# First cross-attention with its operands loaded in final layout and per batch, and feed-forward weights scaled on GpSimd a stage earlier

## What was changed

The load stage is gone: its work moves into the first attention's block. The block-diagonal keys and values and the mask come from memory in final layout, batch by batch; x is loaded in four parts. Statistics and roots of tiles 0 to 7 are taken before the steps, those of tiles 8 to 15 inside them, the root behind GpSimd's subtractions. The casts of constants move to the end of the steps. The integer weights of ffn1 are scaled in place by GpSimd within the steps of the second attention, and in ffn1 GpSimd clears only after the first four normalised tiles. SyncE lays keys as soon as the keys' space is cleared.

```diff
+def first_attention(nc, g, scale, gate, arrays):
...
+        AHEAD, FIRST_TILES = 5, 2 * TPB
+
+        def first_of(t):
+
+            return t // TPB + 1 if t < FIRST_TILES else 2 + t - FIRST_TILES + 1
...
+        @block.sync
+        def _(sp):
+            x_rows = arrays["x"].rearrange("(t p) d -> p t d", p=P)
+
+            def load_batch(b):
+                own = slice(b * TPB, (b + 1) * TPB)
+                sp.dma_start(k_bd[:, b, :, :], arrays["l0x_k"][:, b, :, :]).then_inc(k_loaded[b], 16)
+                sp.dma_start(mask[:, own, :], arrays["mask"][:, own, :]).then_inc(mask_loaded[b], 16)
+                sp.dma_start(v_bd[:, b, :, :, :], arrays["l0x_v"][:, b, :, :, :]).then_inc(v_loaded[b], 16)
+
+            def load_x(b):
+                own = slice(b * TPB, (b + 1) * TPB)
+                sp.dma_start(g.x[:, own, :], x_rows[:, own, :]).then_inc(x_loaded[b], 16)
+            load_x(0)
+            sp.dma_start(g.consts[:, :], arrays["consts"]).then_inc(consts_loaded, 16)
+            load_x(1)
+            load_batch(0)
+            for n, (group, *_rest) in STAY.items():
+                if group == "start":
+                    sp.dma_start(g.w[n], arrays[n]).then_inc(g.loaded[group], 16)
+            load_x(2)
+            load_x(3)
+            for b in range(1, BATCH):
+                load_batch(b)
+            sp.dma_start(pick_f[:, :], arrays["pick"]).then_inc(pick_loaded, 16)
+            sp.wait_ge(zeros_made, 3)
+            g.load_later(sp)
...
+                if k % TPB == 0 and j == 0:
+                    pe.wait_ge(k_loaded[k // TPB], 16)
...
+                    act.wait_ge(centred, first_of(k + 2))
...
+                if k == 0:
+                    act.wait_ge(g.loaded["start"], g.count["start"])
+                    nc.scalar.activation(g.tanh[:, :], w["gates"], ACT.Tanh).then_inc(g.gates_made, 1)
...
         @block.vector
         def _(dve):
+            def first_statistics(lo, hi):
+                for t in range(lo, hi):
+                    nc.vector.bn_stats(first_bn[:, t, :], g.x[:, t, :]).then_inc(first_bn_made, 1)
+                dve.wait_ge(first_bn_made, hi)
+                for t in range(lo, hi):
+                    nc.vector.bn_aggr(first_mv[:, t, :], first_bn[:, t, :]).then_inc(first_mv_made, 1)
+
+            def first_variance(lo, hi):
+                dve.wait_ge(first_mv_made, hi)
+                nc.vector.tensor_tensor(g.norm[:, lo:hi, :], first_mv[:, lo:hi, :], g.zero_eps[:, None, :].to_broadcast([P, hi - lo, 2]),
+                                        ALU.add).then_inc(first_var_made, 1)
+
+            def centre_of(lo, hi, made):
+                dve.wait_ge(first_rstd_made, made)
+                nc.vector.scalar_tensor_tensor(centre[:, lo:hi], g.norm[:, lo:hi, 0], -1.0, g.norm[:, lo:hi, 1],
+                                               ALU.mult, ALU.mult).then_inc(centred, 1)
...
             def step(k, s):
...
+                t = k + AHEAD
+                if FIRST_TILES <= t < TILES:
+                    if t % TPB == 0:
+                        dve.wait_ge(x_loaded[t // TPB], 16)
+                    first_statistics(t, t + 1)
+                    first_variance(t, t + 1)
+                if k == TILES:
+                    nc.vector.tensor_copy(g.ident_bf, g.ident)
+                    nc.vector.tensor_copy(g.ones_bf, g.ones)
+                    nc.vector.tensor_copy(g.in_front, g.in_front_f)
+                    dve.wait_ge(pick_loaded, 16)
+                    nc.vector.tensor_copy(g.pick, pick_f[0:3 * E2, :].rearrange("p (u m) -> p u m", m=P))
...
+                t = k + AHEAD
+                if FIRST_TILES <= t < TILES:
+                    centre_of(t, t + 1, first_of(t))
+
+            for b in range(2):
+                dve.wait_ge(x_loaded[b], 16)
+                first_statistics(b * TPB, (b + 1) * TPB)
+                if b == 0:
+                    dve.wait_ge(consts_loaded, 16)
+                first_variance(b * TPB, (b + 1) * TPB)
+                centre_of(b * TPB, (b + 1) * TPB, b + 1)
...
         @block.gpsimd
         def _(pool):
+            def root(lo, hi, made):
+                pool.wait_ge(first_var_made, made)
+                nc.gpsimd.tensor_tensor(g.norm[:, lo:hi, 1], g.norm[:, lo:hi, 1], g.minus_half.to_broadcast([P, hi - lo]),
+                                        ALU.pow).then_inc(first_rstd_made, 1)
...
+                t = k + AHEAD
+                if FIRST_TILES <= t < TILES:
+                    root(t, t + 1, first_of(t))
...
+            nc.gpsimd.memset(g.zero_rows[:, :], 0.0).then_inc(zeros_made, 1)
+            nc.gpsimd.memset(g.no_tokens[:, :, 0:D], 0.0).then_inc(zeros_made, 1)
+            nc.gpsimd.memset(g.no_tokens[:, :, D:], 1.0).then_inc(zeros_made, 1)
+            for b in range(2):
+                root(b * TPB, (b + 1) * TPB, b + 1)
...
     def lay_out(self, sp):
-        sp.wait_ge(self.cleared, 3)
+        sp.wait_ge(self.cleared, 1)
         sp.wait_ge(self.kv_kept, 1)
         for h in range(HEADS):
             own = slice(h * HDIM, (h + 1) * HDIM)
             sp.dma_start(self.k_bd[own, :, h, :], self.kv_t[own, 0, :].rearrange("p (b k) -> p b k", b=BATCH)).then_inc(self.made, 16)
+        sp.wait_ge(self.cleared, 3)
...
+        SCALE_AT = (4, 6, 8)
...
+                if scale_weights and k in SCALE_AT:
+                    scale_weights(pool, SCALE_AT.index(k))
...
-            pe.wait_ge(g.loaded[name], g.count[name])
-            pe.wait_ge(scaled, 3)
+            pe.wait_ge(g.ffn_scaled, 3)
...
-            dve.wait_ge(g.loaded[name], g.count[name])
-            for w, ints in zip((wg, wu, wd), integers):
-                nc.vector.tensor_scalar(w, ints, float(np.float32(1.0 / 127.0)), None, ALU.mult).then_inc(scaled, 1)
...
+            pool.wait_ge(xn_made, TPB)
             laid.clear_keys()
             laid.clear_values(pool)
...
+            def scale_weights(pool, i):
+
+                ints = w[("ffn1_wg", "ffn1_wu", "ffn1_wd")[i]]
+                pool.wait_ge(g.loaded["ffn1"], g.count["ffn1"])
+                nc.gpsimd.tensor_scalar(ints.bitcast(F32), ints, float(np.float32(1.0 / 127.0)), None, ALU.mult).then_inc(g.ffn_scaled, 1)
...
+    l0x_k = np.zeros((HEADS, HDIM, BATCH, HEADS, KEYS), np.float32)
+    l0x_v = np.zeros((BATCH, CHUNKS * P, HEADS, HDIM + 1), np.float32)
+    for h in range(HEADS):
+        l0x_k[h, :, :, h, :] = by_head[:, :, h, :].transpose(2, 0, 1)
+        l0x_v[:, h * KEYS:(h + 1) * KEYS, h, 0:HDIM] = by_head[:, :, h, :]
+        l0x_v[:, h * KEYS:(h + 1) * KEYS, h, HDIM] = 1.0
```

More of the change, by code:

```diff
@@ L66, in pipeline @@
         step(k, k % 2)
[L69 to L79, removed]
 def every_batch(eng, body):
@@ L161, in cross_attention @@
         by_head = bank_b[:, 0:D + HEADS].rearrange("p (h d) -> p h d", h=HEADS)
-        kv_made, kv_kept, k_spread, v_spread, vt_moved, v_kept, heads_marked = map(
-            sem, "kv_made kv_kept k_spread v_spread vt_moved v_kept heads_marked".split())
-        (xn_made, x_moved, x_kept, q_made, q_kept, scored, topped, shifted, exped, p_moved, p_kept,
+        (x_loaded, k_loaded, v_loaded, mask_loaded) = ([sem(f"{n}_loaded{b}") for b in range(BATCH)] for n in "x k v mask".split())
+        consts_loaded, pick_loaded, first_bn_made, first_mv_made, first_var_made, first_rstd_made, zeros_made = map(
+            sem, "consts_loaded pick_loaded first_bn_made first_mv_made first_var_made first_rstd_made zeros_made".split())
@@ L166, in cross_attention @@
+        (xn_made, x_moved, x_kept, scored, topped, shifted, exped, p_moved, p_kept,
          pv_made, inv_made, mixed_made, m_moved, m_kept, out_made, relued, x_added, bn_made,
-         mv_made, var_made, rstd_made, added_mask, centred, bias_made, biased) = map(sem, (
-             "xn_made x_moved x_kept q_made q_kept scored topped shifted exped p_moved p_kept "
+         mv_made, var_made, rstd_made, added_mask, centred) = map(sem, (
+             "xn_made x_moved x_kept scored topped shifted exped p_moved p_kept "
@@ L169, in cross_attention @@
              "pv_made inv_made mixed_made m_moved m_kept out_made relued x_added bn_made "
-             "mv_made var_made rstd_made added_mask centred bias_made biased").split())
-        if not weights:
-            q_made, q_kept = x_moved, x_kept
+             "mv_made var_made rstd_made added_mask centred").split())
         block = ctx.enter_context(nc.Block())
         groups = [(0, 6), (6, 6), (12, 4)]
-        delta_free = relued if relu else x_added
-        product = bank_a[:, 256:256 + D] if relu else ps_s[:, 2, PAD - D:]
@@ L180, in cross_attention @@
[L180 to L184, removed]
+        product = bank_a[:, 256:256 + D]
+        AHEAD, FIRST_TILES = 5, 2 * TPB
[26 more added lines that the diff above has]
+            g.load_later(sp)
@@ L186, in _ @@
         @block.tensor
         def _(pe):
-            if name in g.loaded:
-                pe.wait_ge(g.loaded[name], g.count[name])
```

(168 more changed lines are left out.)

54 lines of the change are left out of this document (20 added, 34 removed).

## What the kernel has to compute

```python
def _L0_xattn_ref(q, encoder_k, encoder_v, encoder_attention_mask, wo_w, wo_b):
    # q: normalised x; encoder_k = encoder_v = ctx_1024 (4, 77, 128); 16 heads of 8
    qh, kh, vh = _split_heads(q), _split_heads(encoder_k), _split_heads(encoder_v)
    scores = jnp.einsum('bhqd,bhkd->bhqk', qh, kh) + encoder_attention_mask
    weights = jax.nn.softmax(scores, axis=-1)
    ctx = jnp.einsum('bhqk,bhkd->bhqd', weights, vh)
    ctx = ctx.transpose(0, 2, 1, 3).reshape(q.shape[0], q.shape[1], -1)
    return jax.nn.relu(ctx @ wo_w.T + wo_b)
...
    # L1 feed-forward: w_int are int32 (384 x 128), SCALE = 1 / 127
    def _dequant(w_int, dtype):
        return w_int.astype(dtype) * jnp.asarray(SCALE, dtype)
```

## Baseline

| what | value |
|---|---|
| time, median of 3 runs | 1441.49 us (1440.58 to 1444.78) |
| profiled execution: time, span | 1441.3 us, 1439.4 us |
| granted TensorE clock, mean | 0.945 of full speed |
| busy over the span: PE, DVE, ACT, POOL | 87%, 62%, 49%, 45% |
| HBM read, written | 67.06 MB, 35.23 MB |

### One profiled run, no edit

How to read it: one execution, slowest core, us unless ns; L and a number is a source line. 1 busy time by engine, 2 the same in 40 slices (tenths; PEclk the granted TensorE clock), 3 DMA queues, 4 the chain that set the end, 5 groups by cost and what they waited for, 6 DMA issues and landing times. The chain is left out here.

```text
span 1439.4 us, 22765 instructions
## 1 busy us (share of the span) xinstructions
PE 1257.6 (87%) x7390; PEld 871.5 (61%) x7390; DVE 886.5 (62%) x1986; ACT 707.8 (49%) x1910; POOL 643.0 (45%) x704
## 2 busy tenths in 40 slices
PE   2998899999999999969958997799999860999994
PEld 2787447646646745748833786344444320999994
DVE  5676576776786776657755675667675540344444
ACT  1554457547647645737723674235445440444440
POOL 5454471682584488341231121000657565355550
PEclk9999899999999999979979898899999995999997
DMA  6940000000000000100000001000111000678867
GB/s 228 411 178 1 0 1 2 1 1 2 1 1 1 1 1 1 11 1 1 1 4 6 1 1 61 39 1 0 56 48 64 19 31 19 225 271 288 300 219 271
DMA packets 53940, 99.67 MB, mean 69 GB/s; under 512 B 20078, under 2 KB 36178, under 8 KB 53184
## 3 DMA queue, kind: packets, MB, share of 16 engines
q1 hardware_dynamic: 42816, 84.00, 16.1%
q0 software_dynamic: 8704, 13.17, 2.7%
q10 hardware_dynamic: 2304, 1.05, 0.3%
HBM read 67.06 MB, written 35.23 MB: 71 GB/s over the span
## 5 line engine op out<-in xcount | busy, mean ns | idle before, releaser
L1773 PE MATMUL moh_banks<-sb_moh_wp,moh_x_t 128*128 128x512 f32 x480 | 221.3, 603 | 3.6 <-ACT wide_space L1855 3.1
L2028 DVE TENSOR_TENSOR wide_space<-moh_banks,moh_gated 128x1024 f32<-128x1024 f32 x96 | 116.9, 1218 | 56.8 <-PE moh_banks L1773 44.7
L1773 PEld LDWEIGHTS moh_banks<-sb_moh_wp,moh_x_t 128*128 128x128 f32 x480 | 87.2, 192 | 96.8 <-issue 82.9
L1328 POOL DMA_INDIRECT buffers<-mx_rows,mx_slot_u x128 | 126.5, 988 | 41.6 <-issue 41.6
L1534 DVE TENSOR_TENSOR ex_hid<-ex_ps,ex_sil 128x480 f32<-128x480 f32 x64 | 42.1, 657 | 132.9 <-PE ex_ps L1454 105.8
L1855 ACT ACTIVATE wide_space<-moh_banks,moh_gated 128x64 f32<-128x64 f32 x384 | 83.9, 329 | 67.2 <-PE moh_banks L1773 37.8
L2018 DVE TENSOR_REDUCE moh_ntop<-moh_banks 128x1 f32<-128x512 f32 x120 | 77.1, 684 | 64.2 <-PE moh_banks L1711 63.8
L2080 POOL TENSOR_TENSOR moh_half<-moh_spread 128x640 f32<-128x640 f32 x32 | 50.3, 1583 | 134.1 <-DVE moh_spread L2010 134.1
L1864 ACT ACTIVATE moh_probs<-moh_banks,moh_ntop 128x512 f32<-128x512 f32 x120 | 81.7, 687 | 47.7 <-DVE moh_ntop L2018 47.7
L1083 ACT ACTIVATE mx_act_out<-mx_ps_g 128x512 f32<-128x512 f32 x80 | 47.8, 597 | 107.7 <-PE mx_ps_g L959 107.6
L1565 POOL DMA_INDIRECT chosen<-ex_out,ex_rows x80 | 79.1, 988 | 31.4 <-POOL ex_pad_p L1563 18.8
(11 more groups left out here) (393 smaller groups left out, 2930.4 us busy)
## 6 DMA issues: line engine op xcount, KB each, us to landing
sb_moh_wp<-in_l_experts SPq DMA_DIRECT2D x48, 576.0 KB, 6.0
ex_w<-in_l_experts SPq DMA_DIRECT2D x16, 576.0 KB, 7.2
chosen<-zero_rows SPq DMA_DIRECT2D x16, 512.0 KB, 15.4
buffers<-no_tokens SPq DMA_DIRECT2D x10, 772.0 KB, 23.7
ex_rows<-buffers SPq DMA_DIRECT2D x16, 482.5 KB, 3.8
sb_moh_wp<-chosen SPq DMA_DIRECT2D x14, 512.0 KB, 9.4
sb_moh_wp<-in_moh_wp SPq DMA_DIRECT2D x1, 3840.0 KB, 17.9
buffers<-mx_rows,mx_slot_u POOLq DMA_INDIRECT x128, 2.4
```

The lines of the kernel that those rows point to most:

```text
L1328: nc.gpsimd.indirect_dma_start(g.buffers[:, :], bass.IndirectOffsetOnAxis(ap=slot_u[:, s, j, k:k + 1], axis=0), rows[:, s, j, k, :], None, ...
L1773: nc.tensor.matmul(banks[:, e, :], x_t[:, b % 2, j, :], w["moh_wp"][:, kind * ME + e, :], start=True, stop=True).then_inc(projected, 1)
L2028: nc.vector.tensor_tensor(prod[:, s, e:e + width, :].rearrange("p e (h d) -> p e h d", h=MH), banks[:, e:e + width, :].rearrange("p e (h d ...
```

## Forecast, written ahead of the run

The prediction took TensorE to wait for preparation in two places, the opening attention and the feed-forward stage. Savings of 25 and 6 us less 5 us lost make 26 us, so 1415 us, range 1406 to 1424.

## Measured

The edit saved 2.4% of the run time.

The changed kernel took 1407.05 us (median of four runs, 1404.53 to 1410.31); the kernel before, timed beside it, 1441.03 us. The ratio is 0.9761, with a 95% interval of 0.9729 to 0.9793: faster, by 34.0 us. The profiled execution took 1404.53 us, with a span of 1402.7 us against 1439.4 us, 36.7 us less.

A forecast was written before the change was run, and what follows sets the result against it.

The forecast's parts named there:

- minus 25 us at the opening: Opening attention: loading final-form keys and values and preparing only first batches brings first scores from 37.17 to about 12 us.
- the charge of 5 us: First attention's steps for tiles 8 to 15: late statistics add 1 us on VectorE, partly absorbed; 0.6 us lost per step.
- The prediction's 12 us for the first scores: Opening attention: x at about 5 us, statistics and root for four tiles by 9, keys at 10 to 12.
- The strongest rival: Later attention steps: GpSimd's subtractions hold new vector operations, 4 us or more each, 32 us in all; about 1448 us, no chance given.
- The feed-forward term: Feed-forward stage's beginning: removing VectorE's integer scaling frees about 10 us, clearing may take some back; 6 us saved.
- this hold: Feed-forward stage: clearing behind the first normalisation can hold the second batch's normalisation, ahead of the first hidden product.
- The integers on GpSimd a stage earlier: Stage before the feed-forward stage: scaling on GpSimd was claimed small and off the path, with no size given.

## Looking back

### Why the prediction was right, and which of its terms were off

It forecast faster, 1415 us, as a sum of minus 25 us at the opening, plus 5 us in the attention's later steps and minus 6 us in the feed-forward stage. The kernel took 1407.05 us, near the low end of the range of 1406 to 1424. Direction and places were right; all three terms were sized too cautiously, and by the traces they are minus 28.8, 0 and minus 7.5 us. The step that failed outright is the charge of 5 us. That the median lies inside the range is in part luck: the measured terms give 1441 - 28.8 - 7.5 = 1404.7 us, below the range, and two of the four runs lie there (1404.53 us).

**The opening is the main cause, 28.8 of the 36.7 us between the two traces.** The first score product moved from 37.17 to 8.33 us, and the stage behind the attention from 144.36 to 115.73. It needs its parts together. Before, spreading keys and values on chip filled 17.95 to 35.83 us. With keys and values loaded in final form, batch by batch, and all else as before, the first scores came at 21.70 us and the kernel took 1427.47 us, 15.5 us less than the kernel before beside it. With the changed kernel made to wait for the keys and values of all batches, the first scores came at 25.78 us and it took 1423.25 us; with the statistics of all 16 tiles ahead of the steps it took 1416.6 us. So a ready layout alone is not enough: the last part of the 5.3 MB of keys and values landed at 24.9 us, and the gain hangs as much on the first step needing only a quarter of them. The prediction's 12 us for the first scores was too late by 3.7 us: it put the first quarter of x at 5 us (3.75), the root at 9 us (6.44) and the keys at 10 to 12 us (8.33, the last wait, of 0.57 us). Of these only x had a row to start from, its landing as a whole at 7.54 us; the others were estimates without one, on the late side.

**The charge of 0.6 us for each of eight later steps was wrong: they cost nothing.** The prediction took VectorE's added 1 us and let two waits that it had read, 0.35 and 0.46 us, absorb 0.4 us of it. But VectorE's step had a third wait, 0.36 us ahead of the reciprocal, and all three were for TensorE, which was busy for all of the step, 6.09 us before and 6.08 us after, while VectorE went from 4.68 to 5.32 us. VectorE had 1.41 us to spare beside the engine that is full (6.09 less 4.68), and the addition fitted in. Four more vector operations in each of these steps (5.75 us busy) left the step at 6.08 us; eight more (6.49 us busy) made it 6.75 us, with TensorE waiting 0.45 us for VectorE. So the change stands below the edge: a cost of the size charged came only with 1.81 us added to VectorE's busy time, where the change adds 0.64 us.

**The strongest rival, new vector operations held by GpSimd until each later step is 4 us longer or more, did not come: the steps stayed at 6.08 us.** A hold may be there, but it is tiny. VectorE's new addition to the variance takes 0.34 us beside GpSimd's subtraction, and 0.14 us in the kernel with four more operations ahead of it, where it comes behind the subtraction. That is 0.2 us in a step with room.

**The feed-forward term was right in mechanism, 7.5 us instead of 6.** The stage went from 55.09 to 47.57 us. Scaling on VectorE, 10.2 us ahead of the first normalisation, is gone; but the second batch's normalisation, 1.11 us of work, took 7.59 us, as GpSimd's memsets ran beside it. With the clearing moved behind that normalisation it took 1.12 us, and the stage was 2.7 us shorter still. The prediction had named this hold; it gave it 4 us of the freed 10, and it took 2.7. The Trainium skill says in "SBUF — State Buffer", section "SBUF: two separate sides", that GpSimd and a VectorE instruction in a two-port mode need the same pair of ports, which the one that starts first holds exclusively to its end while the other is blocked. If the normalisation ran in such a mode, which no row shows, it ends by that rule with the memsets, and the trace agrees: 7.59 us, ending at 716.82 us, where the second memset ends at 716.67. That SyncE lays the keys earlier gave nothing here: the last transfer of that layout is issued at 780.5 us before and 745.1 us after, over 9 us ahead of the third attention in both.

**The integers on GpSimd a stage earlier cost nothing that shows.** The three scalings took 1.18 us each, at 637, 647 and 658 us, and the time from the beginning of the mixture of heads to that of the feed-forward stage is 591.1 us after and 591.3 us before.

The median moved 34.0 us, less than the 36.7 us of the traces: the changed kernel's four runs lie at 1404.5, 1404.5, 1409.6 and 1410.3 us, and the traced one is the first. The two longer ones were not traced, so their cause stays open; a candidate is the TensorE clock at the end of the attention, below, as their mean granted clock is 0.943 and 0.944, against 0.945 and 0.946.

### What to carry to other kernels

Ahead of a pipelined stage, ask of every preparation how much of it the first step needs, and load or compute only that first: here a ready layout of 5.3 MB helped fully only batch by batch. Before charging work added to an engine in a steady step, read the busy time of every engine over one step, find the one that is full, and count all the idle time that the other has beside it: here an addition of 0.64 us was free with 1.41 us to spare. When a vector operation is put beside a long GpSimd memset, check in the trace whether it lasts as long as the memset, and start the memset behind what the path needs.

### What the runs showed of the hardware that was not expected

The granted TensorE clock at the end of the first attention falls from 1.00 (2.4 GHz) to 0.50 (1.2 GHz), and not at the same place in each kernel. In both kernels below a first wait of TensorE, 0.68 us, ends at about 105.9 us. The changed kernel goes on at 1.00 and falls only at about 112 us, as its last products end; the other falls at once, with products in hand and TensorE shown busy throughout. Busy time by stretches in the changed kernel (stretch and its length in us; PE, PEld, DVE, ACT, POOL with counts; granted clock, DMA share, GB/s):

```profile
106.00:108.00 2.00, 2.00 (x17) 1.82 (x18) 1.36 (x3) 1.46 (x5) 0.00 (x0) 1.00 0.00 0
...
110.00:112.00 2.00, 0.97 (x7) 0.68 (x6) 0.55 (x2) 0.27 (x1) 0.35 (x1) 0.98 0.00 0
112.00:114.00 2.00, 0.34 (x2) 0.05 (x1) 0.82 (x5) 0.28 (x1) 0.25 (x2) 0.50 0.00 0
```

and in the kernel with four more vector operations in each of eight steps, whose last scores came only about 0.1 us later:

```profile
106.00:108.00 2.00, 2.00 (x9) 1.82 (x10) 1.45 (x4) 1.00 (x3) 0.00 (x0) 0.58 0.00 0
108.00:110.00 2.00, 2.00 (x13) 1.98 (x11) 0.11 (x1) 1.27 (x5) 0.00 (x0) 0.57 0.00 0
```

There ten transposes took 2.40 us against 1.31, and the mixture of heads began 2.1 us later (117.83 against 115.73). In the kernel whose first step waited for all keys and values, the last twenty value products took 4.35 us against 2.33, and the stretch from the last scores to the mixture of heads 16.4 us against 13.4. So kernels with the same last products can differ by 2 to 3 us where the clock falls early; why it falls early in one and not in the other stays open. The Trainium skill says in "TensorE: Matmul & The Clock Gate", section "What's actually happening", that the throttled level is the default and activity releases it; the trace agrees with both levels, 0.50 when TensorE stood at the stage's end and 1.00 in the full steps.
